# Two of four tiles of squares added by VectorE before TensorE sums them for the variance

### What does this kernel compute?

```python
def _layernorm(x, g, b, eps=1e-05):
    m = jnp.mean(x, axis=-1, keepdims=True)
    v = jnp.mean(jnp.square(x - m), axis=-1, keepdims=True)
    return (x - m) / jnp.sqrt(v + eps) * g + b
...
h = _layernorm(x, ln1_g, ln1_b)
...            # r, k, v from h and h shifted by one token; gates; output product
x = x + jnp.einsum('btc,dc->btd', r * wkv, tm_Wout)
h2 = _layernorm(x, ln2_g, ln2_b)
...            # r2, k2 from h2 and h2 shifted; v2
x = x + r2 * jnp.einsum('btc,dc->btd', k2, cm_Wv)
```

### What does the change do?

`fold` is a new VectorE operation: it adds tiles 2 and 3 of the squares onto tiles 0 and 1, in one instruction of 128x1024. `var` on TensorE then waits for the fold and sums two tiles instead of four. This is done for all four variances of norm 2 and for those of norm 1 of entries 2 and 3; norm 1 of entries 0 and 1 stays as it was. The fold of norm 1 stands in scan slot 6, that of norm 2 behind scan slot 7, and the first of norm 2 in slot 0 of the first iteration.

```diff
--- before.py
+++ after.py
@@ -207,6 +207,14 @@
 
             return MR if which == 1 and b != 1 else NR
 
+        def folded(which, b):
+
+            return which == 2 or b >= 2
+
+        def folds(which, b):
+
+            return b + 1 if which == 2 else b - 1
+
         def bank(n):
             return psum[:, n, :]
 
@@ -219,6 +227,7 @@
             first_x_loaded xa_loaded sigx_ready y_tile
             z1_ready sq1_ready mean1_done var1_done rs1_ready norm1_ready own1_ready mix_tile mix1_ready
             z2_ready sq2_ready mean2_done var2_done rs2_ready norm2_ready own2_ready mix2_ready mix_columns shifts_ready
+            sq1_folded sq2_folded
             r_mm k_mm v_mm o_mm r2_mm k2_mm v2_mm
             r_evac k_evac v_evac o_evac r2_evac k2_evac k2_ready v2_evac
             x_summed
@@ -1422,6 +1431,12 @@
                 mean = psum[:, 5:6, :].to_broadcast([P, K, T])
                 dve.tensor_tensor(H, xn_all(b), mean, ALU.subtract).then_inc(S[f'z{which}_ready'], 1)
 
+            def fold(which, b):
+
+                dve.wait_ge(S[f'sq{which}_ready'], b + 1)
+                sq = squares(which, b)
+                dve.tensor_tensor(sq[:, 0:2], sq[:, 0:2], sq[:, 2:4], ALU.add).then_inc(S[f'sq{which}_folded'], 1)
+
             def normalise(which, b, between=lambda: None):
 
                 dve.wait_ge(S[f'rs{which}_ready'], b + 1)
@@ -1496,6 +1511,8 @@
                 def open_second():
                     if b >= 2:
                         x_side(b - 2, 3)
+                    if b == 1:
+                        fold(2, 0)
                     product(b, 0)
                     normalise(2, b - 1)
 
@@ -1518,9 +1535,10 @@
                 if nxt:
                     slot(items[5], lambda: y_stage(b + 1))
                     center(1, b + 1)
+                    slot(items[6], lambda: fold(1, b + 1))
                 else:
                     slot(items[5])
-                slot(items[6])
+                    slot(items[6])
                 for m in range(K):
                     final_a(b - 1, m)
                 if nxt:
@@ -1529,6 +1547,7 @@
                 x_new_all(b - 1)
                 if nxt:
                     slot(items[7], settle_second)
+                    fold(2, b)
                 else:
                     it = items[7]
                     fwd(it)
@@ -1618,9 +1638,13 @@
 
             def var(which, b):
                 src = squares(which, b)
-                pe.wait_ge(S[f'sq{which}_ready'], b + 1)
-                for k in range(K):
-                    ins = pe.matmul(STAT, ones, src[:, k], start=(k == 0), stop=(k == K - 1))
+                if folded(which, b):
+                    pe.wait_ge(S[f'sq{which}_folded'], folds(which, b))
+                else:
+                    pe.wait_ge(S[f'sq{which}_ready'], b + 1)
+                n = K // 2 if folded(which, b) else K
+                for k in range(n):
+                    ins = pe.matmul(STAT, ones, src[:, k], start=(k == 0), stop=(k == n - 1))
                 ins.then_inc(S[f'var{which}_done'], 1)
 
             def rkv(b, m, between={}):
```

### What did one profiled run look like?

One profiled execution on the slowest core, in us unless ns is written; L12 is line 12 of the kernel. 1 busy time (PEld: TensorE's weight loads), 2 busy tenths in 40 slices (PEclk: granted clock), 3 DMA queues, 4 the chain that ended last, 5 costly groups with the idle time before them and its releaser, 6 DMA issues.

```text
span 1124.4 us, 13091 instructions
## 1 busy us (share of the span) xinstructions
PE 1048.5 (93%) x4094; PEld 649.4 (58%) x4095; DVE 724.5 (64%) x1346; ACT 513.0 (46%) x778; POOL 472.0 (42%) x432
## 2 busy tenths in 40 slices
PE   0479999999999999999999999998999999999788
PEld 0344444444444444554644444446999999999788
DVE  8998449999999999870787000003555555555376
ACT  4465525656565556341221111113666666666211
POOL 3533003532353236220008777662666666666500
PEclk9999999999999999999999999999999999999889
DMA  4563024432643211321204685357766776677398
GB/s 149 173 213 101 1 38 138 151 101 59 204 151 101 64 39 33 101 38 75 75 1 139 216 286 191 143 174 205 161 157 157 157 156 157 157 157 157 115 405 299
DMA packets 186322, 157.23 MB, mean 140 GB/s; under 512 B 113824, under 2 KB 159392, under 8 KB 184224
## 3 DMA queue, kind: packets, MB, share of 16 engines
q1 hardware_dynamic: 170336, 113.12, 35.6%
q0 software_dynamic: 15936, 43.53, 12.3%
HBM read 67.09 MB, written 68.55 MB: 121 GB/s over the span
## 4 chain that ended last, share of the span: by engine, by line
PE 75%; DVE 17%; issue 4%; DMA 2%; ACT 1%; POOL 0%; ACTq 0%; POOLq 0%; SPq 0%; DVEq 0%
PE banks L1596 24%; PE banks L605 13%; PE banks L616 12%; PE banks L570 10%; PE banks L543 10%; PE banks L675 2%; PE banks L519 2%; DMA arena<-parts 2%; DVE arena L1345 2%; PE banks L1611 2%; DVE arena L1336 2%; DVE arena L1334 1%; DVE arena L1447 1%; DVE arena L1438 1%; PE banks L665 1%
## 5 line engine op out<-in xcount | busy, mean ns | idle before, releaser
L1596 PE MATMUL banks<-arena 128*128 128x512 f32 x896 | 389.7, 595 | 12.2 <-DVE arena L1399 5.1
L1596 PEld LDWEIGHTS banks<-arena 128*128 128x128 f32 x896 | 170.3, 191 | 228.7 <-issue 216.9
L482 POOL DMA_INDIRECT parts<-arena x160 | 171.0, 1069 | 126.4 <-DVE arena L879 101.3
L474 POOL DMA_INDIRECT slots_in<-arena x128 | 129.2, 1010 | 91.1 <-issue 87.1
L605 PEld LDWEIGHTS banks<-arena 128*128 128x128 f32 x1280 | 156.8, 194 | 7.9 <-issue 3.9
L605 PE MATMUL banks<-arena 128*128 128x128 f32 x1280 | 157.4, 277 | 3.0 <-ACT arena L713 3.0
L616 PE MATMUL banks<-arena 128*128 x640 | 151.1, 379 | 0.0
L879 DVE TENSOR_TENSOR arena<-banks,arena 128x512 f32<-128x512 f32 x80 | 55.3, 691 | 119.9 <-PE banks L616 119.9
L616 PEld LDWEIGHTS banks<-arena 128*128 128x128 f32 x640 | 115.6, 190 | 12.5
L543 PE MATMUL banks<-arena 128*128 128x512 f32 x256 | 114.3, 592 | 0.0
L570 PE MATMUL banks<-arena 128*128 128x512 f32 x256 | 114.1, 592 | 0.0
(11 more groups left out here) (179 smaller groups left out, 1239.7 us busy)
## 6 DMA issues: line engine op xcount, KB each, us to landing
slots_in<-arena SPq DMA_DIRECT2D x20, 1120.0 KB, 5.9
arena<-parts SPq DMA_DIRECT2D x16, 1024.0 KB, 10.0
arena<-fT SPq DMA_DIRECT2D x32, 256.0 KB, 2.8
arena<-w2T SPq DMA_DIRECT2D x4, 2048.0 KB, 13.6
arena<-xT SPq DMA_DIRECT2D x4, 1024.0 KB, 7.9
arena<-xT POOLq DMA_DIRECT2D x4, 1024.0 KB, 9.7
arena<-w1T SPq DMA_DIRECT2D x2, 2048.0 KB, 13.1
out<-arena SPq DMA_DIRECT2D x16, 256.0 KB, 6.9
```

The source lines that it names most:

```text
L474: pool.indirect_dma_start(rows_in, bass.IndirectOffsetOnAxis(ap=POSU[:, n, j:j + 1], axis=0), XLR[:, n].bitcast(mybir.dt.uint32), None).th ...
L482: pool.indirect_dma_start(parts, bass.IndirectOffsetOnAxis(ap=DESTU[:, g:g + 1], axis=0), YO[:, i % 4, c], None).then_inc(y_sent[i % 4], 16)
L1596: ins = pe.matmul(out, w[:, k, m * P:(m + 1) * P], x[:, k], start=(k == 0), stop=(k == kt - 1))
```

### How fast was the old version?

| | us |
|---|---|
| time, median of 3 runs | 1136.41 (1134.61 to 1138.21) |
| profiled execution, own time | 1126.11 |
| its span in the trace | 1124.4 |
| PE busy | 1048.5 (93%) |
| DVE (VectorE) busy | 724.5 (64%) |
| ACT (ScalarE) busy | 513.0 (46%) |
| POOL (GpSimd) busy | 472.0 (42%) |

### What happened to the run time?

The kernel now needs 1.0% more time.

The changed kernel took 1149.42 us (median of 4 runs, 1145.06 to 1154.26), the kernel before beside it 1137.10 us (4 runs). The ratio is 1.0105, with a 95% interval of 1.0073 to 1.0137: slower by 12.3 us. The runs of the changed kernel scatter by 9 us, and a second comparison of the same two kernels (the last experiment) gave 1.0066 (1.0042 to 1.0089), or 7.6 us. The kernel before, compared with itself in the same way, gave 1.0034 (1.0010 to 1.0058), so a ratio within about 0.3% of 1 can't be told from none here. The slowdown lies beyond that in both comparisons.

A forecast was written before the change was run, and what follows sets the result against it. The prediction took a chain alternating between TensorE (48.4 us a round) and VectorE (63.4 us) as the bound. Six adds of 1.22 us in VectorE's stretch add 7.3 us, the saved matmuls nothing: 1143.7 us, within 1139.5 to 1148.0.

The forecast's parts named there:

- No variance stands in the chain: Variances run on TensorE during VectorE's stretch, so halving six sums, 1.72 us each, 10.3 us in all, should save nothing.
- the saved matmuls would turn into waiting: TensorE already waits for VectorE's gate product, 1.7 us, three times; the 10.3 us of matmuls saved should only lengthen that.
- One add ahead of the loop's first gate product: On VectorE before the loop's first gate product, one added operation of 1.22 us was to lengthen the chain.
- Two adds a round: In a full round two adds, 1.22 us each, lie between VectorE's centring and gate product: 111.8 us becomes about 114.2.
- One add behind the last centring: After the loop's last centring, where VectorE goes on busily to the last mixes, one add was to cost 1.22 us.
- The strongest way to the other side: If TensorE's queue were the limit and VectorE had room, 10.3 us saved, 1126 us; faster by over 0.3% had chance 0.07.

The follow-up runs named there:

- the last experiment: The changed kernel, unedited, run once more against the kernel before for a firmer ratio and a second trace: 1147.20 us against 1139.61 us, ratio 1.0066 (1.0042 to 1.0089).

### Why was the prediction right in direction and its number fell short?

**The main cause, as measured.** A round runs from one gate product of VectorE, which frees a bank for TensorE, to the next. VectorE holds the chain for 63.4 of its 111.8 us, and the change puts two adds there, one for each norm. The round grew from 111.84 to 115.32 us: 2.27 us are the adds themselves, and 1.2 us net come from collisions with GpSimd: the second add, that of norm 2, holds up GpSimd's products, whose delay stretches two later VectorE operations by 2.1 us, while 0.9 us of earlier collisions go away. With scans of the same length in the adds' place these two operations kept nearly their length, a round was 113.25 us, and the kernel took 1.0020 of the kernel before, against 1.0105 and 1.0066 for the changed kernel. The loop ends 8.4 us later in the first pair of traces and 8.0 us in the second.

**No variance stands in the chain, so the saving is worth nothing: nearly right for the rounds, wrong ahead of them.** With the shorter sums alone the kernel took 1.0013 (0.9988 to 1.0039) of the time before, and rounds were 112.7 us, not shorter; without the clock loss below they would be 111.0. With the adds kept and the four-tile sums put back, a round was 116.3 us instead of 115.3, so beside the adds the saving was worth 1.0 us, by keeping one more VectorE operation clear of GpSimd's (3.09 us for three of them without it, 2.07 with it). The forecast that the saved matmuls would turn into waiting holds: TensorE's waits for the gate product went from 5.1 to 11.0 us. One part of this was not foreseen: after a longer wait the granted clock can fall, and the 104 pieces behind it then take 46.60 us instead of 44.90. With the shorter sums alone TensorE waited 3.19 us and started again at 294.16 us; the clock was 0.50 (1.2 GHz) from 296 to 298 us and 1.00 (2.4 GHz) from 299 us on. The Trainium skill, "TensorE: Matmul & The Clock Gate", section "What's actually happening", has these two levels, chosen by how busy TensorE has been. The trace agrees on the levels; which waits end in a fall does not come out of it.

**One add ahead of the loop's first gate product, 1.22 us lost: wrong step.** No round precedes it. There VectorE waits for the variance itself, which the kernel before shows as a single wait of 10.66 us, and the sum of four tiles does stand in its chain:

```profile
160.93 3.45 PE banks L1623 x8
```

VectorE's timeline there in the kernel before and then in the changed one:

```profile
154.44 0.69 DVE L1402 TENSOR_TENSOR arena<-arena,banks 128x512 f32<-128x512 f32 x1
165.79 0.75 DVE L1428 SCALAR_TENSOR_TENSOR arena<-banks,arena 128x512 f32<-128x512 f32 x1 [10.66 <-ACT arena L1107]
```

```profile
154.48 1.22 DVE L1438 TENSOR_TENSOR arena<-arena 128x1024 f32<-128x1024 f32 x1
...
165.18 0.75 DVE L1443 SCALAR_TENSOR_TENSOR arena<-banks,arena 128x512 f32<-128x512 f32 x1 [8.09 <-ACT arena L1116]
```

The add of 154.48 fits into the wait, which falls from 10.66 to 8.09 us, and the half sum is worth 1.4 us in the chain: from the mean to the gate product it was 36.20 us before (179.80 - 143.60), 34.77 after (179.20 - 144.43) and 34.78 with the shorter sums alone. It is not the full 1.72 us of the half sum, as ScalarE, which makes the inverse root, was still loading a table (1.28 us) until 163.8 us. So this place gave 1.4 us where 1.2 us were to be lost.

**Two adds a round, 2.44 us: mis-sized.** Measured: 3.47 us. The forecast named GpSimd only as something that might make an add somewhat dearer, and put nothing into the sum for it. The adds kept 1.22 us each in the record, 1.14 us from start to start. It was GpSimd's product that was stretched, to 2.17 us, and its delay then hit other VectorE operations. It is the norm 2 add that does it: with adds for norm 1 only, a round at full clock took 112.06 us, 0.2 us above the kernel before. The Trainium skill, "SBUF — State Buffer", section "Who interferes with whom", says that VectorE and GpSimd contend only for a port pair that they share, as an exclusive lock; that a VectorE instruction with two SBUF inputs contends with a GpSimd one that reads SBUF; and that one with at most one SBUF input does not, outside the 2-port modes. The traces agree: beside the add (two SBUF inputs) GpSimd's product took 0.9 us longer, and beside the scan (one input from PSUM) it stayed at 1.27 us.

**One add behind the last centring, 1.22 us: mis-sized.** Measured: the stretch from the last gate product to the loop's end grew by 2.1 us (146.62 to 148.70). About 1.1 us of it came before the router pieces started, the add; the other 1.0 us are 24 router pieces at 7.54 us instead of 6.09, after TensorE's wait there had grown from 1.12 to 2.99 us, with the granted clock at 0.50 from 496 to 499 us. The forecast had no term for the clock.

**The sum.** Forecast +7.3 us as 1.2 + 4.9 + 1.2. Measured in the loop: -0.6 + 6.9 + 2.1 = +8.4 us (the -0.6 has 0.8 us of a slower start of TensorE at 74 to 107 us in it, ahead of every changed instruction; without it the first term is -1.4 and the loop grew by 7.6 us). That the sum came near is luck: the three terms were wrong by -2.6, +2.0 and +0.9 us, and that cancelled.

**The number, 1143.7 us within 1139.5 to 1148.0.** The first comparison gave 1149.42 us, outside, and +12.3 us. The second gave +7.6 us. The loop's growth was the same in both pairs of traces (8.4 and 8.0 us); what scatters is the part behind the loop, which the change does not touch: 574.3 and 588.7 us in two traces of the kernel before, 588.4 and 587.8 us in two of the changed one. The range held no term for it. The medians' runs themselves were not traced, so that this scatter made the difference between 12.3 and 7.6 us is inferred. An estimate from their spans, if each run had the loop of its kernel's traces, leaves behind the loop 585 us before and 589 us after in the first comparison, and 588 and 587 us in the second.

**The strongest way to the other side, 1126 us by TensorE's queue, did not come about:** a round with the shorter sums alone took 112.7 us, where that way needed 108.4.

What stays open: why the part behind the loop, up to the first stage of the routed experts, differs by 14 us between executions, and which of TensorE's waits of about 2 to 3 us are followed by a lower clock.

### What carries over to other kernels?

Before moving work from one busy engine to another, find which engine holds the chain in each half of a round; work taken from the other half comes back as waiting. Look at places outside the steady round by themselves, since there the same step can pay (here 1.4 us) or be free. When VectorE and GpSimd both work from SBUF, price an added two-input operation by what it does to GpSimd's next operations as well as by its own length, and where one input can come from PSUM, measure that form too (here a round of 113.25 instead of 115.32 us).

### What did the runs show of the hardware?

- A VectorE add of two SBUF tiles and a GpSimd product of two SBUF tiles did not run together: GpSimd's, recorded 0.16 us behind the add, took 2.17 us for 1.27. A VectorE operation of two SBUF tiles, recorded 0.05 us ahead of a GpSimd product, was the one stretched, 1.86 us for 0.75. Even a 128x2 VectorE operation was, recorded 0.02 us ahead of one: 1.30 us for 0.31, until the product's end. A scan with its factor in PSUM (1.22 us) ran beside a GpSimd product (1.27 us) without either being stretched.
- TensorE's clock fell behind some waits of 2.0 to 3.2 us and not behind others. With norm 1 adds only it fell after 1.98 us (104 pieces in 46.60 us) and stayed after 1.99 us (the stretch of 152 pieces in 65.50 us as before). With scans it stayed after one wait of 3.19 us (104 pieces in 44.90 us) and fell after the next (152 pieces in 67.20 us). A fall cost 1.4 to 1.7 us on 104 or 152 pieces, where it lay in the chain.
